# A Mamba-2 mixer in float32, rebuilt with channels on partitions

## What was changed

The mixer's loop runs over 16 pairs q of group and sequence, and everything after the turn of B and hs keeps channels on partitions. The gate is projected like the other tiles, eight steps of 512 tokens, two beside each chunk of the pair ahead. For the state's part the state is the stationary operand; for the diagonal part the stationary operand is xch of one head (64 columns) and the decayed scores are what streams, so that two heads fill the two halves of one output tile. The gated result needs no turn and is split in high and low fp32r parts, as are the output weights (three fp32r products in place of a float32 one). exp(A_cum) comes as rows from DRAM, broadcast over partitions. The sum of squares is a Square on ScalarE, a tree of adds on GpSimd and a matmul with ones. VectorE now makes the product with dt, the casts of the result and of the output weights' low part; input weights are loaded and split for each sequence. The clip of the decay differences stays on VectorE.

```diff
--- before.py
+++ after.py
...
+            for g in range(G):
+                for n in range(2):
+                    sp.dma_start(dr["exp_rows"][g, :, n].rearrange("c t l -> t c l"),
+                                 v[g * GH + n:(g + 1) * GH:2, :].rearrange("t (c l) -> t c l", l=P)).then_inc(row_out, 16)
...
             act.activation(lastT[:, :], pt[0][0:NT, 0:H], ACT.Copy).then_inc(lastT_s, 1)
-            act.wait_ge(tok_s, 2 * NT)
-            act.activation(small[:, 1, :, :], ac_tok[:, :, :], ACT.Exp).then_inc(ea_s, 1)
+            act.wait_ge(scan_s, NT)
+            act.activation(v[:, :], ac[:, :], ACT.Exp).then_inc(ea_s, 1)
...
+        step_bank = [bank[2], bank[3], bank[0], bank[1]]
+        state_bank, duo, score_bank, out_bank = bank[2:4], bank[4:6], bank[6], bank[7]
+        gate_bank = bank[0:2]
         per = lambda ap: ap.rearrange("p (h c) -> p h c", c=HP)
-        heads = lambda n, c: spread(small[:, n, c, :], HP)
...
+                g = q // B
+                if it >= RING:
+                    sp.wait_ge(w_low, it - RING + 1)
+                if i < GT:
+                    n, js = i // 4, chunk(i % 4)
+                    src = dr["w_in"][g, 3 + 2 * n:3 + 2 * n + 4 * (KD - 1) + 1:4, :, js].rearrange("t p c -> p t c")
+                    dst = tiles(ring[:, it % RING, :])
...
+                sp.wait_ge(conv, CT * q + CT)
+                sp.wait_ge(silu, CT * q + CT)
+                if c > 1:
+                    sp.wait_ge(base_s, OFFS * q + c - 1)
+                for s in range(2):
+                    sp.dma_start(ea[s * HP:(s + 1) * HP, :, :],
+                                 dr["exp_rows"][q // B, BT_ * (q % B) + c, s].rearrange("t l -> (t l)").unsqueeze(0)
+                                 .broadcast_to([HP, GT * P]).rearrange("p (t l) -> p t l", l=P)).then_inc(ea_in, 16)
...
+            def step(it, out, b):
+                bs = slice(b * S, (b + 1) * S)
+                pe.wait_ge(w_low, it + 1)
+                for t in range(KD):
+                    last = product(pe, out[:, :], (wh[:, it % 2, chunk(t)], wl[:, it % 2, chunk(t)]),
+                                   (xh[:, t, bs], xl[:, t, bs]), t == 0, t == KD - 1)
+                last.then_inc(proj, 1)
...
+            def finish(q, c):
+                n = BT_ * q + c
+                pe.wait_ge(tree, 3 * n + 3)
+                pe.wait_ge(cbm, min(n + 3, BT_ * (q + 1)))
+                pe.matmul(score_bank[:, P:P + 1], sgT[:, q % 2, 0, chunk(c)], ones[:, 0:1],
+                          start=True, stop=True).then_inc(ss_mm, 1)
+                pe.wait_ge(u_low, n + 1)
+                pe.wait_ge(wo_low, GT * (q // B + 1))
+                if n:
+                    pe.wait_ge(acc_s, n)
+                for t in range(GT):
+                    last = product(pe, out_bank[:, :], (uh[:, t, :], ul[:, t, :]), (woh[:, t, :], wol[:, t, :]),
+                                   t == 0, t == GT - 1)
+                last.then_inc(out_mm, 1)
...
+            pe.wait_ge(set_s, 1)
+            for j in range(GT):
+                gate(0, j)
+            for q in range(Q):
+                for n in range(CT):
+                    own(q, n)
+                    if n == 2 and q:
+                        finish(q - 1, last_chunk)
+                    if n >= 3:
+                        turn(q, n - 2)
+                pe.wait_ge(silu, CT * q + 2)
+                score(q, 0)
+                for c in range(BT_):
+                    gate(q + 1, 2 * c)
                     if c == 0:
+                        turn(q, CT - 2)
+                        turn(q, CT - 1)
                     else:
+                        pe.wait_ge(st_new, OFFS * q + c)
+                        pe.wait_ge(y_s, BT_ * q + c)
+                        for t in range(GT):
+                            last = pe.matmul(duo[t // 4][:, chunk(t % 4)], state[:, chunk(t)], CTt[:, chunk(c)],
                                              start=True, stop=True)
                         last.then_inc(off_mm, 1)
+                    if c < last_chunk:
+                        score(q, c + 1)
+                    gate(q + 1, 2 * c + 1)
+                    pe.wait_ge(mready, BT_ * q + c + 1)
+                    pe.wait_ge(xch_s, BT_ * q + c + 1)
+                    if c:
+                        pe.wait_ge(off_scaled, OFFS * q + c)
+                    else:
+                        pe.wait_ge(hs_moved, hs_s * (q + 1))
+                    for h in range(GH):
+                        t, s = h // 2, h % 2
+                        last = pe.matmul(duo[t // 4][s * HP:(s + 1) * HP, chunk(t % 4)],
+                                         hs[:, c, h * HP:(h + 1) * HP], mix[:, c % 2, h, :], start=True, stop=True)
+                    last.then_inc(diag_mm, 1)
+                    if c < last_chunk:
+                        pe.wait_ge(xdec_s, OFFS * q + c + 1)
+                        if c:
+                            pe.wait_ge(st_new, OFFS * q + c)
+                        else:
+                            pe.wait_ge(conv, CT * (q + 1))
+                        for n in range(2):
+                            last = pe.matmul(state_bank[n][:, :], Btok[:, c, :], half(xdec, n), start=True, stop=True)
                         last.then_inc(st_mm, 1)
                     if c:
+                        finish(q, c - 1)
+            finish(Q - 1, last_chunk)
...
+            def gate_out(q, j):
+                if q >= Q:
+                    return
+                act.wait_ge(proj, gate_item(q, j) + 1)
+                if q >= 2:
+                    act.wait_ge(ss_mm, BT_ * (q - 1))
+                act.activation(sgT[:, q % 2, j, :], gate_bank[j % 2][:, :], ACT.Silu).then_inc(gate_silu, 1)
...
+                    act.wait_ge(g_s, BT_ * q + c + 1)
+                    act.activation(sgT[:, q % 2, :, chunk(c)], uT[:, :, chunk(c)], ACT.Square,
+                                   scale=GC ** -0.5).then_inc(sq_s, 1)
...
+            def decayed(q, c):
+                n = OFFS * q + c
+                pool.wait_ge(xch_s, BT_ * q + c + 1)
+                if n:
+                    pool.wait_ge(st_mm, n)
+                pool.tensor_tensor(per(xdec), per(hs[:, c, :]), factor(q, DEC, c), ALU.mult).then_inc(xdec_s, 1)
+            def square_tree(q, c):
+                n = BT_ * q + c
+                sq = sgT[:, q % 2, :, chunk(c)]
+                pool.wait_ge(sq_s, n + 1)
+                for i, w in enumerate((4, 2, 1)):
+                    if i:
+                        pool.wait_ge(tree, 3 * n + i)
+                    pool.tensor_tensor(sq[:, 0:w, :], sq[:, 0:w, :], sq[:, w:2 * w, :], ALU.add).then_inc(tree, 1)
...
+                for c in range(BT_):
+                    low_part(gate_item(q + 1, 2 * c + 2))
+                    if c:
+                        pool.wait_ge(off_scaled, OFFS * q + c)
+                        pool.wait_ge(skipped, GT * (q + 1))
+                        pool.tensor_tensor(uT[:, :, chunk(c)], uT[:, :, chunk(c)], ea, ALU.add).then_inc(base_s, 1)
+                        if c < last_chunk:
+                            pool.wait_ge(off_mm, OFFS * q + c)
+                            pool.wait_ge(st_new, OFFS * q + c)
+                            pool.tensor_tensor(per(state[:, :]), per(state[:, :]), factor(q, EAL, c),
                                                ALU.mult).then_inc(st_dec, 1)
+                    low_part(gate_item(q + 1, 2 * c + 3))
                     if c:
+                        inverse_root(q, c - 1)
+                    if c + 1 < last_chunk:
+                        decayed(q, c + 1)
+                    square_tree(q, c)
+            inverse_root(Q - 1, last_chunk)
...
+            def high_part(it):
+                if it >= Q * ITEMS:
+                    return
+                dve.wait_ge(w_in[it % RING], 16 * (it // RING) + 16)
+                if it >= 2:
+                    dve.wait_ge(proj, it - 1)
+                dve.tensor_copy(wh[:, it % 2, :], ring[:, it % RING, :]).then_inc(w_high, 1)
...
+            def mixed(q, c):
+                n = BT_ * q + c
+                dve.wait_ge(cbm, n + 1)
+                dve.wait_ge(exped, n + 1)
+                dve.tensor_tensor(mix[:, n % 2, :, :], mix[:, n % 2, :, :],
+                                  BTt[:, chunk(c)].unsqueeze(1).broadcast_to([P, GH, P]), ALU.mult).then_inc(mready, 1)
+            def times_dt(q, c):
+                dve.wait_ge(small_in[q % 2], 64 * (q // 2) + 64)
+                dve.wait_ge(hs_moved, hs_s * (q + 1))
+                dve.tensor_tensor(per(hs[:, c, :]), per(hs[:, c, :]), factor(q, DT_, c), ALU.mult).then_inc(xch_s, 1)
+            def add(q, c):
+                n = BT_ * q + c
+                r = BT_ * (q % B) + c
+                dve.wait_ge(rr_s, n + 1)
+                dve.wait_ge(out_mm, n + 1)
+                dve.scalar_tensor_tensor(out=acc[:, r, :], in0=out_bank[:, :], scalar=rr[:, r:r + 1],
```

(223 more changed lines are left out.)

446 lines of the change are left out of this document (166 added, 280 removed).

## The program it belongs to

```python
proj = einsum('bsd,ed->bse', x, in_proj_w)               # gate | hs, B, C | dt
hBC = silu(causal_conv(hBC, conv_w, 4 taps) + conv_b)    # hs, Bm, Cm
dt = clip(softplus(dt + dt_bias), 0, 100)
xch = hs * dt;  A_cum = cumsum(dt * -exp(A_log)) inside each chunk
L = exp(A_cum[l] - A_cum[s]) for l >= s, else 0
Y_diag = (C B^T * L) @ xch
states = B^T (exp(A_cum[last] - A_cum) * xch), carried from chunk to chunk by exp(A_cum[last])
Y = Y_diag + exp(A_cum) * (C @ prev_state) + hs * D
g = Y * silu(gate)
out = g * rsqrt(mean over the group's 1024 channels of g^2 + eps) * norm_w
return out @ out_proj_w.T
```

## Where the time went without the edit

| | |
|---|---|
| median of 3 runs | 3201.65 us (3196.78 to 3207.72) |
| profiled execution | 3208.6 us, span 3206.9 us |
| PE busy | 2880.3 us (90%) |
| DVE busy | 2059.0 us (64%) |
| ACT busy | 1341.0 us (42%) |
| POOL busy | 1049.7 us (33%) |
| granted TensorE clock, mean | 0.955 |
| VectorE's convolution step, 128x511 | 0.749 us, x480 |
| VectorE's cast to fp32r, 128x512 | 0.42 us |
| GpSimd's low part, 128x512 | 1.30 us |

### One profiled run, no edit

The page is one execution under the profiler, slowest core; times in us unless marked ns, Lnnn a source line. Parts: engine busy times, 40 slices in busy tenths (PEclk is TensorE's granted clock), DMA queues, the critical chain, the costliest instruction groups (busy, mean ns, idle before and its releaser), DMA issues. The chain is left out here.

```text
span 3206.9 us, 34319 instructions
## 1 busy us (share of the span) xinstructions
PE 2880.3 (90%) x12676; PEld 2068.6 (65%) x12676; DVE 2059.0 (64%) x3579; ACT 1341.0 (42%) x2272; POOL 1049.7 (33%) x642
## 2 busy tenths in 40 slices
PE   2999999999999999999999998599979999999994
PEld 1766766766766766766766765476457667776673
DVE  2775775775775775775874874432176677776676
ACT  3543443542542542542542543895033333323433
POOL 1354354354354354354354363100031101111102
PEclk7999999999999999999999999799989999999997
DMA  2310311311311311310310311341010000000001
GB/s 83 109 53 37 107 53 37 106 53 37 106 58 39 100 59 37 100 64 32 106 60 31 109 57 34 109 131 42 7 68 1 34 34 33 33 1 33 34 1 43
DMA packets 89078, 181.96 MB, mean 57 GB/s; under 512 B 49992, under 2 KB 51152, under 8 KB 77520
## 3 DMA queue, kind: packets, MB, share of 16 engines
q1 hardware_dynamic: 88912, 179.77, 16.6%
HBM read 174.50 MB, written 5.25 MB: 56 GB/s over the span
## 5 line engine op out<-in xcount | busy, mean ns | idle before, releaser
L582 PE MATMUL mb<-wout,gT 128*128 128x512 f32 x1024 | 469.1, 612 | 18.9 <-ACT gT L677 18.9
L776 DVE SCALAR_TENSOR_TENSOR shared<-mb,cw,shared 128x511 f32<-128x511 f32 (+2 forms) x480 | 359.3, 749 | 134.2 <-ACT shared L650 122.7
L582 PEld LDWEIGHTS mb<-wout,gT 128*128 128x128 f32 x1024 | 195.8, 196 | 247.5 <-issue 225.0
L112 PE MATMUL mb<-xh,in_wh 128*128 128x512 f32 x640 | 269.9, 422 | 38.3 <-POOL in_wl L720 38.3
L788 DVE TENSOR_SCALAR mix<-mix,msmall 128x128 f32<-128x128 f32 x1024 | 268.4, 337 | 0.0
L1296 ACT ACTIVATE sc<-sc,nb 128x256 f32<-128x256 f32 (+1 forms) x256 | 120.2, 470 | 351.5 <-DVE nb L1221 351.5
L650 ACT ACTIVATE shared<-mb,cw 128x512 f32<-128x512 f32 x160 | 124.6, 778 | 340.1 <-PE mb L114 340.0
L114 PE MATMUL mb<-xh,in_wl 128*128 128x512 f32 x640 | 258.2, 403 | 0.0
L113 PE MATMUL mb<-xl,in_wh 128*128 128x512 f32 x640 | 257.5, 402 | 0.0
L689 ACT ACT_TABLE_LOAD x64 | 82.1, 1283 | 410.2 <-DVE u L848 410.0
L1267 POOL TENSOR_TENSOR wl<-wqkv,wh 128x512 fp32r<-128x512 f32 x40 | 50.2, 1287 | 605.8 <-ACT wh L1280 605.8
(11 more groups left out here) (209 smaller groups left out, 6295.1 us busy)
## 6 DMA issues: line engine op xcount, KB each, us to landing
mix<-decay_rows SPq DMA_DIRECT2D x64, 1024.0 KB, 4.7
ring<-in_w_in SPq DMA_DIRECT2D x144, 256.0 KB, 2.9
wout<-in_w_out SPq DMA_DIRECT2D x8, 2048.0 KB, 7.3
wqkv<-in_w_qkv SPq DMA_DIRECT2D x8, 1536.0 KB, 6.5
q<-in_codes SPq DMA_DIRECT2D x14, 768.0 KB, 6.7
am<-in_scales SPq DMA_DIRECT2D x28, 384.0 KB, 4.7
wo<-in_w_o SPq DMA_DIRECT2D x8, 1024.0 KB, 8.6
msmall<-decay_small SPq DMA_DIRECT2D x8, 320.0 KB, 5.3
```

What stands on the lines that cost most here:

```text
L112: pe.matmul(out, lh, rh, start=start, stop=False)
L582: last = pe.matmul(bank[2][:, :], gT[:, t, :], wout[:, t, :], start=(t == 0), stop=(t == GT - 1))
L776: ins = dve.scalar_tensor_tensor(out=tmp[:, n % TMP, a:], in0=bank[n % 4][:, 0:512 - a], scalar=cw[:, i, TAPS - 1 - a:TAPS - a], in1=tmp[: ...
```

## Measured

The kernel now needs 11.3% more time.

The rebuilt kernel takes 3565.42 us (median of 4 runs, 3564.19 to 3575.1), the kernel before beside it 3204.68: a ratio of 1.1135 (95% interval 1.1104 to 1.1166), 361 us slower, where 3115 us was forecast. The kernel before has itself two levels, near 3182 and near 3207 us, so ratios to it that were taken in different sets of runs can differ by 0.8% by that alone.

What follows compares the result with a forecast made beforehand. The prediction took VectorE as the mixer's bound, about level with TensorE, at 236 us a group with waits. Its sum was 3202 - 112 (eight groups) + 25 (prologue) = 3115 us, range 2970 to 3265.

Steps and rivals of the forecast that it cites:

- The mixer is a loop of eight groups of about 250 us.: Mixer before the change: eight groups of about 250 us, 2000 of 3202 us, TensorE busy 239.4 us of each.
- the prediction's own rule: Mixer after the change: a group takes 236 us, 14 us less than before, 112 us over eight groups.
- TensorE loses work: 203 to 217 us a group.: Mixer, TensorE: cheaper output projection, no turns of the gated result, diagonal product kept or halved; 203 to 217 us against 239.
- VectorE gains work: 216 to 230 us a group.: Mixer, VectorE: 6 to 7.5 us more a chunk, 160 to 173 a group, plus about 56 of convolution and casts.
- The two new products of SBUF tiles: VectorE, chunks: two added operations in the gating product's form, 2.7 us each there, taken as 2 to 2.7.
- It becomes the bound, about level with TensorE: Mixer: VectorE bounds a group, about level with TensorE; with waits of 5 to 8 us per batch, 236 us.
- The prologue, 25 us.: Before the mixer: first batch's gates with nothing beside them and more decay rows written give back about 25 us.
- The named way to the other side: Chunks: VectorE and GpSimd slow each other, VectorE 23 us a chunk, group 257, kernel about 3280; chance of slower 0.21.

Runs made afterwards that it cites:

- all three edits: The rebuilt kernel with VectorE's weight cast put before the convolution, the clip on ScalarE, and output weights made for the first group alone: 3051.37 us, ratio 0.9537.

## Review

### Why the prediction was wrong

**The main cause of the outcome.** The rebuilt mixer has less work for TensorE, but ties the engines to each other at three places, so that neither TensorE nor VectorE is busy more than 79% of a group. First, weights are split per sequence in two slots, and the cast for step n+2 stands behind the convolution of tile n: exchanging the two lines took 125 us off (3565 to 3441 us). Second, the clip on VectorE, slowed by GpSimd's work beside it: moving it to ScalarE alone took 146 us off, and both together 356 of the 361 us that were lost (3209 us, ratio to before 1.0042). Third, the loading and splitting of the output weights among the chunks: with those of the first group reused by all, which changes the result, the kernel was 118 us faster by that alone and 158 us on top of the other two (3051 us), where TensorE again sets the pace.

**"The mixer is a loop of eight groups of about 250 us."** Wrong. A group before was 238.6 us; the window read was 11 us too long, as its end was not checked against the first product of the next group. By the prediction's own rule, 236 us a group, the saving would have been 2.6 and not 14 us a group, and the sum 3206 us, no change. This step alone makes 91 us of the miss.

**TensorE loses work: 203 to 217 us a group.** The busy time was 215, but by two errors that cancel. The sum started from 239.4 us, which held 10.8 us of the next group: with the group's own 228.6 it would have been 192 to 206. The output projection as three fp32r products runs at the spacing read before, 0.23 us each. The two heads do run side by side: 1.97 us a chunk at the full clock for 32 records that stream 128 columns, where 16 records of the state's product, with weights twice as wide, take 1.95 us (at 1311.35); the diagonal products of a chunk took 3.68 us before. The rest of the 215 us is the clock: in the kernel with all three edits, at the full clock, TensorE is busy 98.2 us a pair, 196 a group. In the first pair's chunks it was granted at 0.84 on average, after TensorE's waits; there one chunk's diagonal products took 3.68 us again. With the same 13380 instructions TensorE was busy 2798 us in this kernel and 2654 with all three edits. The Trainium skill states in TensorE: Matmul & The Clock Gate, Part 1, that the clock is throttled by default and activity releases it; the trace agrees, with products 0.43 us apart at a granted clock of 0.50 behind a wait of 3.2 us (1392.3), against 0.23 before it.

**VectorE gains work: 216 to 230 us a group.** The sum was right, 217, but again by errors that cancel. The two new products of SBUF tiles were taken at 2 to 2.7 us: the one with dt took 1.21 and the low part of the result 1.50 in the median. Their model, the gating product, took 2.92 us in the median before and 1.22 at least, the latter with no GpSimd instruction beside it; in the kernel after it runs beside none and takes 1.21. Also, the 166.1 us that the sum started from held 4 us of the next group. Against that, the clip was taken unchanged, at 4.2 us a chunk, and took 6.5; with two of GpSimd's operations in the chunks cut to slivers its total fell from 418.6 to 316.0 us. The price moved to whichever instruction runs beside GpSimd.

**"It becomes the bound, about level with TensorE", with waits of 5 to 8 us a batch, 236 us a group.** This is the step that failed, the waits on top of the larger sum. The longer busy time of a pair was 109 us, the pair 139.5: 31 us of waits instead of 5 to 8. Over eight groups, 279 us instead of 236 are 344 of the 450 us by which the time was missed. In the group looked at, about 17 of them lie in the convolution stretch (48 us with VectorE busy 31) and 12 in the chunks (90 us, the mean of the two pairs, with VectorE busy 78). When two engines have nearly the same load and pass work back and forth, the sum of neither is the period. The sum has to be made along the loop, and the loop of the convolution stretch could be added up from rows of the kernel before: 2.8 + 0.78 + 2.3 + 0.42 + 1.3 us and the turns between, about 8 us for two steps, against 5.6.

**The prologue, 25 us.** It was 43 us: 131.7 against 88.3 up to the first convolution, 18 us of the miss.

**The named way to the other side**, VectorE and GpSimd slowing each other until VectorE needs 23 us a chunk and the kernel 3280 us, had the right actors, but not the way it works: VectorE was busy 19.4 us a chunk, not 23, and the time was lost in waits. And 3280 us is far below the 3565 measured.

### What to carry to other kernels

When a change brings two engines to nearly equal load, don't take the larger sum as the period: write down the ring of hand-overs around each double buffer and divide it by the number of slots. Work that only prepares a later step, here a cast, belongs ahead of the work that waits for the present one; here two exchanged lines were worth 125 of 3565 us. When a slot that served two steps serves one, the distance to its refill halves, and an order that was harmless before may no longer be.

### What the runs showed of the hardware

- A VectorE tensor_scalar of 128x128 float32 takes 268 ns alone and up to 2400 beside GpSimd; a run of sixteen takes 3.21 us beside nothing of GpSimd and 8.04 beside 5.4 us of it. GpSimd waits the other way: its power of one column takes 0.55 us alone, and 3.68 us beside VectorE's products of two SBUF tiles.
- Two float32 matmuls with 64-column weights into the two halves of one output tile run side by side: 32 records in 1.97 us, against 3.68 us for 16 heads with 128-column weights.
- The same 13380 TensorE instructions took 2798 us of busy time at a mean granted clock of 0.906, with many waits between them, and 2654 us at 0.956, with few.
